# Extra transposes of the identity on TensorE in a graph layer: 52 among the last three edge groups, 40 ahead of the experts

### What is the reference?

```python
xn = _layernorm(x, axis=-1)
# _L0_gnn_ref
msgs = edge_weight[:, None] * x[edge_src]
agg = jax.ops.segment_sum(msgs, edge_dst, num_segments=N)
h = (1.0 + eps[0]) * x + agg
h = jax.nn.relu(h @ w1 + b1)
return h @ w2 + b2
# _L0_mix_ref: Q, K = elu(x Wq) + 1, elu(x Wk) + 1
KV = jnp.einsum('nshd,nshv->nhdv', K, v)
...
msg = _layernorm(msg, g1, b1)
h = jnp.concatenate([x, msg], axis=-1) @ W1
h = jax.nn.relu(h) @ W2
msg = _layernorm(h, g2, b2)
return x + msg
# _L0_ffn_ref, with xf the rows after a second layernorm
probs = jax.nn.softmax(logits, axis=-1)
top2_vals, top2_idx = jax.lax.top_k(probs, 2)
h = jax.nn.gelu(xf @ w1 + bb1, approximate=False)
y = h @ w2 + bb2
return (acc + we[:, None] * y, None)
```

### What was edited?

A helper turns the identity matrix by the identity into a PSUM bank, n times, and signals nothing. TensorE calls it in the last step of the edge groups with n = 12 ahead of the first group, 20 ahead of the second part of the step and 20 ahead of the third group (all into bank 5), and with n = 40 (into bank 7) after the router, ahead of the waits with which the experts start. Nothing reads what these transposes write.

```diff
+    def keep_warm(pe, out, n):
+
+        for _ in range(n):
+            pe.transpose(out[:, 0:P], ident[:, :], ident[:, :])
+
     def pe_graph(pe):
...
                 ins.then_inc(S["m2_ready"], 1)
+            if i == STEPS2 - 1:
+                keep_warm(pe, ps_hid, 12)
             pe_group(pe, here[0])
+            if i == STEPS2 - 1:
+                keep_warm(pe, ps_hid, 20)
             if i == 0:
                 transpose_kx()
...
             for g in here[2:]:
+                if i == STEPS2 - 1:
+                    keep_warm(pe, ps_hid, 20)
                 pe_group(pe, g)
...
                     ins.then_inc(S["xg_T"], 1)
 
+        keep_warm(pe, bank[7], 40)
         pe.wait_ge(S["rows_ready"], 1)
         pe.wait_ge(S["low_by_pool"], POOL_LOWS)
```

### What does the profiler show before the change?

One profiled execution on the slowest core, in us unless ns is written; L12 is line 12 of the kernel. 1 busy time (PEld: TensorE's weight loads), 2 busy tenths in 40 slices (PEclk: granted clock), 3 DMA queues, 4 the chain that ended last, 5 costly groups with the idle time before them and its releaser, 6 DMA issues.

```text
span 824.9 us, 14644 instructions
## 1 busy us (share of the span) xinstructions
PE 726.3 (88%) x5098; PEld 672.2 (81%) x5098; DVE 540.2 (65%) x1399; ACT 254.2 (31%) x700; POOL 506.9 (61%) x533
## 2 busy tenths in 40 slices
PE   1799999799999999999999999844599999999960
PEld 0698998788999999999999999833488988988850
DVE  5765666535766757566665755269777777777757
ACT  5711111012233333333333232451143433334420
POOL 1477777777777777777777777800345555555420
PEclk9999999969999999999999999855599999999985
DMA  9557444533334343445334356450022222222277
GB/s 284 182 173 206 135 130 131 110 103 106 113 109 119 113 117 110 119 119 164 114 111 115 109 170 207 154 194 0 20 70 78 75 73 72 77 72 77 71 240 265
DMA packets 63036, 103.29 MB, mean 125 GB/s; under 512 B 15226, under 2 KB 43855, under 8 KB 62836
## 3 DMA queue, kind: packets, MB, share of 16 engines
q0 software_dynamic: 24192, 66.09, 27.4%
q1 hardware_dynamic: 35186, 32.45, 12.5%
q10 hardware_dynamic: 3586, 3.80, 1.4%
HBM read 85.21 MB, written 17.09 MB: 124 GB/s over the span
## 4 chain that ended last, share of the span: by engine, by line
PE 63%; POOL 17%; issue 6%; DVE 5%; DMA 5%; SPq 3%; ACT 1%; POOLq 0%; DVEq 0%
POOL e_w L432 16%; PE bank L1289 15%; PE bank L445 13%; PE bank L560 9%; PE bank L549 4%; PE bank L1355 3%; PE bank L1348 3%; SPq L1485 2%; PE bank L582 2%; PE bank L464 2%; PE bank L470 2%; PE bank L593 2%; PE bank L1369 2%; DMA mix_w<-expert_results 1%; DMA e_w<-xn_rows,c_src 1%
## 5 line engine op out<-in xcount | busy, mean ns | idle before, releaser
L432 POOL DMA_INDIRECT e_w<-xn_rows,c_src x392 | 379.0, 967 | 143.9 <-issue 114.9
L445 PEld LDWEIGHTS bank<-spare,e_w 128*128 128x128 f32 x1568 | 192.7, 197 | 17.9 <-issue 12.0
L445 PE MATMUL bank<-spare,e_w 128*128 128x64 f32 x1568 | 192.6, 278 | 11.1 <-DMA e_w<-xn_rows,c_src 10.6
L1310 POOL DMA_INDIRECT aggT<-xn_rows,from_row x56 | 59.0, 1053 | 113.7 <-PE bank L1369 54.9
L632 DVE TENSOR_TENSOR aggT<-aggT,bank 128x128 f32 x98 | 27.7, 283 | 112.9 <-PE bank L445 72.5
L1388 ACT ACTIVATE aggT<-bank,e_b 128x128 f32<-128x128 f32 x224 | 61.1, 384 | 85.9 <-PE bank L1355 85.9
L1289 PE MATMUL bank<-xT_parts,aggT_parts 128*128 x224 | 84.4, 387 | 2.4 <-DVE aggT_parts L1417 2.4
L1316 POOL DMA_INDIRECT expert_results<-aggT,to_row x56 | 56.0, 999 | 35.5 <-DVE aggT L1428 27.4
L1289 PE MATMUL bank<-mix_w_parts,aggT_parts 128*128 x224 | 74.1, 341 | 0.0
L1415 DVE CAST aggT_parts<-aggT 128x256 fp32r<-128x256 f32 (+1 forms) x112 | 39.0, 348 | 37.9 <-ACT aggT L1388 31.7
L560 PE MATMUL bank<-xT,mix_w 128*128 128x128 f32 x400 | 61.7, 277 | 0.0
(11 more groups left out here) (228 smaller groups left out, 1313.8 us busy)
## 6 DMA issues: line engine op xcount, KB each, us to landing
e_w<-xn_rows,c_src POOLq DMA_INDIRECT x392, 2.8
q_w<-in_L_ffn_W SPq DMA_DIRECT2D x4, 1024.0 KB, 6.0
e_w<-in_L_ffn_W SPq DMA_DIRECT2D x4, 1024.0 KB, 5.8
xn_rows<-e_w SPq DMA_DIRECT2D x5, 640.0 KB, 5.3
q_w<-xn_rows SPq DMA_DIRECT2D x25, 128.0 KB, 2.3
xn_rows<-q_w SPq DMA_DIRECT2D x25, 128.0 KB
xres<-in_x SPq DMA_DIRECT2D x4, 640.0 KB, 9.0
e_w<-expert_results SPq DMA_DIRECT2D x5, 512.0 KB, 7.1
```

Of the source, the lines that this page charges most:

```text
L432: pool.indirect_dma_start(out=ring[c % RING], out_offset=None, in_=xn_rows[:, :], in_offset=bass.IndirectOffsetOnAxis(ap=c_src[:, c:c + 1] ...
L445: ins = pe.matmul(win(g)[:, m * WIN:(m + 1) * WIN], ring[s][:, m * P:(m + 1) * P], onehot[:, g % HOTS, j, :], start=(j == 0 and m == 0), s ...
L1310: pool.indirect_dma_start(out=xg[:, b, :], out_offset=None, in_=xn2_rows[:, :], in_offset=bass.IndirectOffsetOnAxis(ap=from_row[:, 2 * i + ...
```

### How fast was the old version?

| | |
|---|---|
| median of three runs | 828.13 us (825.32 to 828.93) |
| profiled execution: its time, its span | 826.81 us, 824.9 us |
| TensorE busy (matmuls), weight loads | 726.3 us (88%), 672.2 us (81%) |
| VectorE, GpSimd, ScalarE busy | 540.2, 506.9, 254.2 us |
| mean granted TensorE clock | 0.932 of full |
| chain that ended last | TensorE 63%, GpSimd 17%, VectorE 5%, DMA 5% |

### What did the forecast say?

Where the change acts, TensorE was taken to set part of the pace and transfers the rest; -0.3 us in the last edge step and about 0.3 us gained at the experts gave -0.6 us: 827.5 us, range 824.3 to 831.0.

### Faster or slower?

The kernel needs nearly the same time, 0.25% more.

The changed kernel takes 829.46 us (median of 17 runs, 827.56 to 831.65), the kernel before 827.21 us beside it (17 runs, 823.28 to 830.28): a ratio of 1.0025 with a 95% interval of 1.0013 to 1.0037, 2 us slower. The time lies inside the range that was given, but the kernel became slower where a gain of 0.6 us had been forecast (827.5 against 828.13). The profiled execution took 830.20 us with a span of 828.3 us; the mean granted clock rose from 0.932 to 0.945.

The account below looks back on a forecast made before the run.

Parts of the forecast that it names:

- The 52 turns take 6.0 us, the wait absorbs 2.2, and the last group starts 3.7 us later.: Last edge step: turns cost 52 x 0.115 = 6.0 us, the gap absorbs 2.2, last group starts near 533.1.
- The full clock gives back 1.75, 1.8 and 0.5 us, 4.05 in all.: After the last gather: a full clock saves 1.75 us on the last group, 1.8 on sixteen products, 0.5 on last eight.
- The strongest way to the other side: the clock drops all the same.: Clock drops at VectorE's wait after the last group; 3.7 us buy 1.8, 40 turns overrun 0.7; about 831 us; slower 0.10.
- The rest of the tail and the routing gain little.: Behind the last edge step, tail and routing wait mostly for VectorE and gain little; no size given.
- The 40 turns end near 590.5 us and gain 0.3.: Ahead of the experts: a clock rising after some 4 us ends them near 590.5; the end moves about 0.3 us.

### Why was the prediction wrong?

The forecast was a gain of 0.6 us, 0.3 of it in the last edge step and 0.3 at the start of the experts; the full change lost 2.0 us.

The main cause of the loss is the 32 turns that stand ahead of the first two parts of the last edge step, where TensorE has work ready. With these 32 alone the kernel took 828.45 us, 1.0029 of the kernel before (1.0014 to 1.0043), as much as with all 52 (1.0026) and with the full change (1.0025, and 1.0033 when it was run again). With the same 32 turns moved behind the last score, where TensorE waits for the router anyway, the ratio was 0.9998 (0.9981 to 1.0015), and with only the 20 turns that stand in TensorE's wait for the last gather 0.9993 (0.9981 to 1.0005). With 92 turns behind the last expert product it was 0.9997 (0.9979 to 1.0014). So neither turning as such nor the longer program costs the 2 us; the place of the 32 does. (TensorE had work ready there in six of the seven traces without these turns; in the seventh it waited 1.43 us ahead of the first group.) They also buy hardly any clock: averaged over the executions, the granted clock was 0.9355 with them and 0.9351 in the kernel before beside them.

Point by point:

- *The 52 turns take 6.0 us, the wait absorbs 2.2, and the last group starts 3.7 us later.* Right: they took 5.7 us from start to start, and from the step's first product to the last group it is 12.5 us in all three traces with them, 9.1 on average in six traces without any turns in that step (7.9 to 11.1). That is 3.4 us later.
- *The full clock gives back 1.75, 1.8 and 0.5 us, 4.05 in all.* This step failed, by its size. Against the first trace of before it held, even with something over: 12.8 us from the last group to the router instead of 17.3. But that trace was one with a long half-clock stretch. In the six traces without turns the same stretch takes 14.8 to 17.3 us, 16.0 on average, and in the three with all 52 it takes 12.9, so the clock gives back about 3.1 us where 3.4 are paid: the step comes to +0.3 us instead of -0.3. A difference of two large terms was taken from one execution, in which the larger term happened to be near its best case.
- *The strongest way to the other side: the clock drops all the same.* It happened where only the 32 turns ran: the clock fell at about 535.6 us, behind a group that had not waited, and the sixteen products took 3.57 us. With 52 turns it did not fall there, in any of the three traces. The Trainium skill (TensorE: Matmul & The Clock Gate, Why this matters for your kernels) advises against idle gaps between bursts of matmuls that are longer than any in this step, as the clock goes to half behind them. The traces agree that it goes to half behind a gap, but it did so here behind waits of only 0.97 to 2.22 us, so the waits of this step were not short enough to be safe.
- *The rest of the tail and the routing gain little.* The routing lost, which the sum had put at nothing: from its first reduction to the list of rows it is 40.1 us in both traces of the full change, 39.4 to 39.5 in the three of before. The whole difference is one wait of VectorE of 0.7 us between two of its own instructions, which is 0.3 us with 52 turns and 0.4 with the 32 alone. It is also 0.4 with the 32 behind the last score, where no time was lost, so it can't be the main cause. Why VectorE waits there was not tried. The waits of VectorE from 548 to 560 us in the changed kernel (engine, line, waited for: us in total, times, longest):

```profile
DVE aggT L1177 <- DVE wts L1176: 0.7, 1, 0.7
```

- *The 40 turns end near 590.5 us and gain 0.3.* They took 6.9 us, as forecast, beginning 2.2 us later with all the rest, and ended 0.8 us ahead of the first rows. Alone they measured 0.9989 (0.9973 to 1.0004), which is no difference. Together with the 52, both traces show a loss that had not been foreseen: the first products end sooner, the third pair of gathers doesn't, TensorE waits 2.66 us instead of 0.98, the clock falls, and the next eight transposes take 1.91 us instead of 1.04. From the list of rows to the first expert result it is 21.5 us instead of 21.0, and to the end of the program 239.9 and 239.7 us, where the nine other traces have 238.4 to 239.1: about 1.0 us lost instead of 0.3 gained. Half of that comes only in the last combination of the results, and what causes it there was not tried. In the trace with the 40 alone the third wait was 1.16 us, the eight transposes took 1.04 and none of this loss appears (238.6).

What stays open is where in the execution the loss of the 32 turns lies. They cost 2.3 us in time, but in the one trace with them alone the stretch up to the router is only 0.4 us longer than the mean of the six traces without (25.5 against 25.1), the wait of VectorE adds 0.4, and from the list of rows to the end it is 0.3 more than the mean of the others. The rest, some 1.3 us, is less than the scatter of these six (22.6 to 26.5), so one trace can't place it. The start of the last step, on average 523.0 us in the four traces with the 32 turns ahead of work and 522.1 in the seven without, is not shown to be something that they cause: it scatters from 520.2 to 523.2 in the kernel before alone, it was latest (523.8) with the 32 turns behind the last score, where no time was lost, and no instruction there depends on what comes later. But these few traces can't rule out a part of it either.

### What carries over to other kernels?

Filler work on TensorE for its clock was free here only where TensorE waited anyway; each turn ahead of ready work is a sure delay (0.11 us here), while what the clock gives back depends on the execution. Where a forecast is the difference of a sure cost and such a gain, take the gain from several traces, and if only one is at hand, treat it as a draw and let the sum lean to the cost. Ask also what the work sped up runs into next: here it met a gather that did not come sooner, and the clock fell in the longer wait. And align two traces at an event ahead of the change before reading a difference: here 2.9 of 3.4 us between the profiled spans had arisen before the change could act.

### What did the runs show of the hardware?

- The start of the last step in unchanged code scattered over 3.0 us in three executions of the kernel before (520.2 to 523.2) and up to 523.8 in the others. The differences arise before 205 us, where TensorE waits for gathers (6.7 us in total from 100 to 205 us in the kernel before, 10.1 in the changed one) and the granted clock falls and rises, 0.90 on average in that stretch. Between 205 and 520 us, where the clock is 1.00, the distance of any of the other ten executions from the first stays within 0.4 us.
- How short a wait can stand ahead of a fall of the clock: in the last edge step it fell to half in a wait for a gather, or at most some 2 us behind its end, in six traces, in which this wait was 0.97, 1.43, 1.61, 2.03, 2.11 and 2.22 us, and once, with the 32 turns alone, where TensorE had been idle for only 0.48 us. Behind the same 0.48 us it stayed full with the 52 turns and with the last 20.
- Transposes alone brought the clock up: it was 0.50 while TensorE began the 40 turns of the identity at 585.86 us, and rose with nothing else running on it (0.84 over 590 to 592 us, 1.00 behind that). With the 40 turns alone it rose between 588 and 590 us.
- The full change has a delay outside the span: in 9 of its 29 executions the time was 2.9 to 3.4 us above the span, in the other 20 and in 147 executions of the kernel before and of the other variants 1.8 to 2.0. On average that is 0.4 us of its loss. The cause was not tried.
